# Expert blocks of a gated attention and MoE layer: rows loaded by quarters of columns and turned in 32x32 squares on VectorE, in place of a transpose on PE

**Profile.** One profiled execution on the slowest core, in us unless ns is written; L12 is line 12 of the kernel. 1 busy time (PEld: TensorE's weight loads), 2 busy tenths in 40 slices (PEclk: granted clock), 3 DMA queues, 4 the chain that ended last, 5 costly groups with the idle time before them and its releaser, 6 DMA issues.

```text
span 314.1 us, 7669 instructions
## 1 busy us (share of the span) xinstructions
PE 304.9 (97%) x2017; PEld 245.5 (78%) x2017; DVE 240.9 (77%) x806; ACT 216.8 (69%) x439; POOL 187.7 (60%) x188
## 2 busy tenths in 40 slices
PE   7899999999999999999999999999999999999996
PEld 7656565757566675755648999989999999999996
DVE  4977569899989999888998778995555555587775
ACT  2688587585757758571552778769888888788761
POOL 5146143188787878858472787877776555555450
PEclk9999999999999999999999999999999999999999
DMA  6886341011110111102043314333333222583844
GB/s 166 250 229 214 109 137 33 0 53 43 35 50 29 60 42 46 47 12 84 17 122 77 79 54 124 93 88 115 102 107 98 73 72 73 175 243 100 257 133 134
DMA packets 40957, 31.20 MB, mean 99 GB/s; under 512 B 5660, under 2 KB 36945, under 8 KB 40917
## 3 DMA queue, kind: packets, MB, share of 16 engines
q1 hardware_dynamic: 35456, 21.88, 25.2%
q0 software_dynamic: 4192, 8.44, 8.0%
q10 hardware_dynamic: 1268, 0.40, 0.6%
HBM read 16.95 MB, written 11.88 MB: 92 GB/s over the span
## 4 chain that ended last, share of the span: by engine, by line
PE 79%; DVE 8%; ACT 4%; issue 4%; DMA 3%; ACTq 1%; SPq 1%; DVEq 0%
PE B_o L933 18%; PE B_o L867 17%; PE B_uv L922 17%; PE B_S L849 5%; PE B_o L876 4%; PE B_uv L839 3%; PE B_uv L831 3%; ACT s_rel L662 3%; PE B_m L892 2%; DMA gb<-L_attn_beta 2%; PE B_xT L823 2%; PE B_m L804 2%; DVE K L1391 2%; DMA th_v<-y 1%; PE B_m L886 1%
## 5 line engine op out<-in xcount | busy, mean ns | idle before, releaser
L568 POOL DMA_INDIRECT y<-u,xb x67 | 67.5, 1008 | 41.9 <-ACT u L695 29.9
L528 POOL DMA_INDIRECT slots<-rows,pos x64 | 68.2, 1066 | 18.1 <-issue 17.8
L933 PE MATMUL B_o<-W2s,K 128*128 x568 | 75.9, 277 | 1.6 <-DVE acc L1192 0.8
L933 PEld LDWEIGHTS B_o<-W2s,K 128*128 128x128 f32 x568 | 69.0, 192 | 3.2 <-issue 2.9
L867 PE MATMUL B_o<-K,v 128*128 128x512 f32 x128 | 60.4, 598 | 0.0
L922 PE MATMUL B_uv<-xbT,t 128*128 128x128 f32 x288 | 38.0, 275 | 0.0
L867 PEld LDWEIGHTS B_o<-K,v 128*128 128x128 f32 x128 | 22.6, 190 | 17.9 <-issue 17.4
L684 ACT ACTIVATE t<-W1s 128x644 f32 x36 | 26.5, 738 | 14.2 <-DVE yd L1397 13.0
L849 PE MATMUL B_S<-qk 128*128 128x512 f32 x64 | 34.2, 616 | 1.3 <-DVE qk L1158 0.3
L922 PEld LDWEIGHTS B_uv<-xbT,t 128*128 128x128 f32 x288 | 35.0, 192 | 0.5 <-issue 0.5
L1391 DVE TENSOR_TENSOR K<-B_uv,t 128x512 f32<-128x512 f32 x36 | 24.6, 687 | 13.0 <-PE B_uv L922 13.0
(11 more groups left out here) (239 smaller groups left out, 634.3 us busy)
## 6 DMA issues: line engine op xcount, KB each, us to landing
xb<-slots SPq DMA_DIRECT2D x71, 65.0 KB, 1.9
x_all<-L_attn_x SPq DMA_DIRECT2D x8, 256.0 KB, 2.9
W1s<-L_ffn_W SPq DMA_DIRECT2D x1, 2048.0 KB, 9.3
rows<-rows SPq DMA_DIRECT2D x8, 256.0 KB, 2.6
x_all<-y SPq DMA_DIRECT2D x4, 512.0 KB, 4.5
out<-acc SPq DMA_DIRECT2D x7, 256.0 KB
y<-u,xb POOLq DMA_INDIRECT x67, 2.6
slots<-rows,pos POOLq DMA_INDIRECT x64, 2.3
```

What stands on the lines that cost most here:

```text
L528: pool.indirect_dma_start(out=slots, out_offset=bass.IndirectOffsetOnAxis(ap=pos[:, q % 2, c:c + 1], axis=0), in_=rows[:, q % 2, c // T, c ...
L568: pool.indirect_dma_start(out=y2, out_offset=bass.IndirectOffsetOnAxis(ap=xb[:, k, D:D + 1].bitcast(u32), axis=0), in_=yb[:, k, :], in_off ...
L933: last = nc.tensor.matmul(B_y[n % 2], hT[:, n % 2, c * P:(c + 1) * P], W2s[:, bass.ds(w + c * D, D)], start=(c == 0), stop=(c == T - 1))
```

**Timings so far.**

- median of 3 runs: 315.55 us (315.35 to 316.78)
- profiled execution: 315.86 us, its span 314.1 us
- PE, PE weight load busy: 97%, 78%
- VectorE, ScalarE, GpSimd busy: 77%, 69%, 60%
- granted TensorE clock: 1.00
- largest DMA queue (the one SyncE feeds): 35,456 packets, 21.88 MB, 25.2% of 16 engines
- chain that ended last: PE 79%, VectorE 8%, ScalarE 4%, DMA 3%

**Computes.**

```python
# x: (8, 512, 128); attention part first, then the expert part on its output
x = x + attn(layernorm(x))                # gated attention, squared relu scores
# ffn: 8 experts, F = 512, top 2 of 8 for every one of the 4096 rows
xn = (x - mu) * rsqrt(var + eps) * gamma + beta
probs = softmax(xn @ Wr + br)
scores, idx = top_k(probs, 2)
full_e = relu(xn @ W1_e + b1_e) @ W2_e + b2_e
c_e = relu(b1_e) @ W2_e + b2_e
x = x + residual(x) + sum_k scores_k * (full[idx_k] - c[idx_k] + sum_e c_e)
```

**Patch.** The table of slots stays as it was. A block is loaded by five transfers in place of one: four quarters of columns, 128 rows x 32 values each, which go to 32 partitions each, so that partition 32i + r holds, for the rows r, 32 + r, 64 + r and 96 + r of the block, the columns of quarter i; and one for the two last words of each row, into a tile of its own (`xw`). VectorE then turns each 32x32 square, which gives the block with columns on partitions and rows in order. ScalarE reads that from SBUF. The transpose on PE and its two PSUM tiles go.

```diff
+Q = 32
+LOADS = T + 1
...
-        B_T = (B_xT[:, 0:P], B_S[:, 0, 0:P])
...
-        xb = sb("xb", [P, NSLOT, RW])
+        xb = sb("xb", [P, NSLOT, T, Q])
+        xw = sb("xw", [P, NSLOT, RW - D])
+        xr = sb("xr", [P, 2, D])
...
-            return 16 * (n // NSLOT + 1)
+            return 16 * LOADS * (n // NSLOT + 1)
...
             def load_block(n):
                 k = n % NSLOT
                 row = sp.value_load(row_tab[0:1, n:n + 1], min_val=0, max_val=SLOTS - P)
-                sp.dma_start(xb[:, k, :], slots[bass.ds(row, P), :]).then_inc(blk_loaded[k], 16)
+                rows_of_block = slots[bass.ds(row, P), :]
+                for i in range(T):
+                    sp.dma_start(xb[i * Q:(i + 1) * Q, k, :, :],
+                                 rows_of_block[:, i * Q:(i + 1) * Q].rearrange("(j r) a -> r j a", r=Q)).then_inc(blk_loaded[k], 16)
+                sp.dma_start(xw[:, k, :], rows_of_block[:, D:]).then_inc(blk_loaded[k], 16)
...
             def block_input(n):
-                act.wait_ge(xbT_ps, n + 1)
+                act.wait_ge(xr_ready, n + 1)
                 after(act, h_ps, n - 1)
-                nc.scalar.activation(xbT[:, n % 2, :], B_T[n % 2], ACT.Identity, bias=fb_col[:, :],
+                nc.scalar.activation(xbT[:, n % 2, :], xr[:, n % 2, :], ACT.Identity, bias=fb_col[:, :],
                                      scale=fg_col[:, :]).then_inc(xbT_ready, 1)
...
-            def block_rows(n):
-                te.wait_ge(blk_loaded[n % NSLOT], loads_of(n))
-                after(te, xbT_ready, n - 1)
...
-                nc.tensor.transpose(B_T[n % 2], xb[:, n % NSLOT, 0:D], ident[:, :]).then_inc(xbT_ps, 1)
...
+            def block_rows(n):
+                dve.wait_ge(blk_loaded[n % NSLOT], loads_of(n))
+                after(dve, xbT_ready, n - 1)
+                nc.vector.transpose(xr[:, n % 2, :], xb[:, n % NSLOT, :, :].rearrange("p j a -> p (j a)")).then_inc(xr_ready, 1)
```

More of the change, by code:

```diff
@@ L271, in build_layer @@
         blk_stored = [sem(f"blk_stored{n}") for n in range(NSLOT)]
-        xbT_ps, xbT_ready = sem("xbT_ps"), sem("xbT_ready")
+        xr_ready, xbT_ready = sem("block_rows_turned"), sem("xbT_ready")
         h_ps, h_ready = sem("h_ps"), sem("h_ready")
@@ L568, in put @@
                 pool.indirect_dma_start(
-                    out=y2, out_offset=bass.IndirectOffsetOnAxis(ap=xb[:, k, D:D + 1].bitcast(u32), axis=0),
+                    out=y2, out_offset=bass.IndirectOffsetOnAxis(ap=xw[:, k, 0:1].bitcast(u32), axis=0),
                     in_=yb[:, k, :], in_offset=None, bounds_check=ROWS * TOPK - 1,
@@ L695, in weighted @@
                 nc.scalar.activation(yb[:, n % NSLOT, :], yd[:, n % 2, :], ACT.Copy,
-                                     scale=xb[:, n % NSLOT, D + 1:D + 2]).then_inc(y_ready, 1)
+                                     scale=xw[:, n % NSLOT, 1:2]).then_inc(y_ready, 1)
             scaled_x(0)
@@ L991, in _ @@
                     transpose_x(n)
-                if a == BATCH - 1:
-                    block_rows(0)
-                    block_rows(1)
                 attend(a, q, (3,))
@@ L1010, in _ @@
                     hidden(n)
-                if n + 2 < NBLK:
-                    block_rows(n + 2)
                 if n >= 1:
@@ L1414, in owners @@
                     dve.wait_ge(blk_loaded[n % NSLOT], loads_of(n))
-                ts(owner_i[:, :], xb[:, k:k + NLAST, D:D + 1].rearrange("p n a -> p (n a)").bitcast(i32), 1, None,
+                ts(owner_i[:, :], xw[:, k:k + NLAST, 0:1].rearrange("p n a -> p (n a)").bitcast(i32), 1, None,
                    ALU.arith_shift_right).then_inc(owner_step, 1)
@@ L1481, in _ @@
                     xT_rest(n, q)
+                if a == BATCH - 1:
+                    block_rows(0)
+                    block_rows(1)
                 gate(a, q)
@@ L1498, in _ @@
                     hidden_relu(n)
+                if n + 2 < NBLK:
+                    block_rows(n + 2)
                 if n == 2:
```

**Predicted.** SyncE's issuing was taken to bound the kernel: 158.5 + 71 x 2.5 = 336 us, plus 14 us other issues gives 350, plus 5 + 17 + 8 us gives 380. The forecast was 378 us, between 348 and 412.

**Outcome.** New time over old: 1.395, so slower.

| | before | after |
|---|---|---|
| median | 315.6 us (315.17 to 316.98, 10 runs) | 440.66 us (438.18 to 442.59, 10 runs) |
| ratio | | 1.395, 95% interval 1.391 to 1.398 |
| span of the profiled execution | 314.1 us | 440.8 us |
| packets on SyncE's DMA queue | 35,456 | 76,352 |

The change makes the kernel 125 us slower. The page of the kernel after: busy shares, granted clock in 40 slices, SyncE's DMA queue and the chain that ended last.

The account below looks back on a forecast made before the run.

Parts of the forecast that it names:

- SyncE's issues as the pace of the blocks: Block loads: five issues take SyncE 2.5 us per block, above the 1.8 us PE would want, so SyncE sets the pace.
- the price of an issue: SyncE's block loads: each of four extra issues costs at least 0.33 + 0.03 us, on top of 1.1 us per block.
- The other work of SyncE: Between the blocks, SyncE also issues zeroed tails, copied rows and results of six batches: some 14 us.
- The lead of 16 blocks: Block loads: SyncE's 16 slots of lead over the compute engines are eaten up at 2.5 us per block.
- The tail: After the last load at 350 us: landing 5 us, some nine blocks 17 us, last additions and stores 8 us.
- PE's 7.8 us: PE's block step: removing the transpose, 0.11 us in each of 71 blocks, is worth 7.8 us at most.
- a turn that "mostly fits": VectorE's block step: a 128x128 turn of about 0.3 us mostly fits beside 0.29 + 0.69 us in a 1.89 us period.
- The rival that the small packets are slow in the DMA engines: Block loads, rival posed with the experiments: 640 small packets per block in place of 128 cost the time; no chance given.

Follow-up runs that it names:

- the turn alone: The changed kernel with one load per block as before, VectorE's turn kept, column quarters not exchanged (result not the reference's): 320.64 us, ratio 1.017.

**Why the prediction was wrong.**

The direction was right and the size was not: 378 us forecast, between 348 and 412, and 440.7 us measured against 315.6 before. The mechanism was right too, SyncE's issues as the pace of the blocks; the price of one issue was too low.

**The main cause is SyncE, which issues five transfers per block in place of one, at 3.17 us per block, where the compute engines need 1.8 to 1.9 us.** With the block's one load cut into five by rows, the transpose left on PE and the packets half as many as in the changed kernel (37,799 against 76,352 on SyncE's queue), the kernel took 439.4 us, within 1.3 us of it. Five issues alone are enough for the loss. That the two times are so near is partly luck: an undisturbed block takes 3.25 us there, and the long issues told of below add 8.8 us less. With the turn on VectorE and one load per block, which leaves out the exchange of the column quarters, it took 320.6 us.

**The step that failed is the price of an issue.** The forecast took an extra issue at 0.36 us, its own duration (0.33) and a register move (0.03), and called that a lower bound, but built its sum on it. The starts of the four quarters are 0.50 us apart, with 0.32 us of issue in each. In the 0.18 us between, the trace has two instructions of SyncE on the transfer's own line, a register operation of 37 ns and a move of 29 ns, and the steps from one to the next. Four times 0.14 us, 1.18 in place of 1.1 us from the last issue of a block to the first of the next, and 2.54 rounded down to 2.5 make 3.17 us per block where 2.5 was used. From the first load to the last that is 46 us (70 x 3.17 + 1.99 against 71 x 2.5) of the 59 us by which the last load came later than forecast (409 against 350 us).

The kernel before already had several issues in a row, the loads of the last results:

```profile
306.73 1.76 SPq L431 DMA_DIRECT2D v<-y  x4
```

Their starts are (1.76 - 0.43) / 3 = 0.44 us apart, with fixed addresses, and the last issue of the four is 0.43 us long. With 0.44 in place of 0.36 the forecast's own sum gives about 406 us (158.5 + 71 x 2.86 + 14 + 30), 35 us short in place of 63. Two issues in a row with an address known only at run time, as in the changed kernel, did not occur on SyncE before, so the 0.50 us could be read in none of its rows.

The Trainium skill, in Perfetto Trace Analysis, "DMA Instruction — HWDGE (DVE, Sync)", has the profiler's window of a DMA issue end when the sequencer is free for the next instruction, with the data movement outside it. The trace agrees for what it shows: SyncE's next issue comes long before the 1.7 us in which a quarter lands. The same page, "What 'DMA-bound' means", names the issuing engine's track, solid with DMA slices, as a way to be bound; here SyncE hardly ever waits while its queue takes 22.6% of the 16 DMA engines. The track isn't solid, though: the five issues are 1.6 of the 3.17 us (4 x 0.316 + 0.352), and instructions for addresses and row numbers fill the rest.

**The other work of SyncE was taken about right, and one part was not seen.** The forecast had 14 us for zeroed tails, copied rows and results; the traces give 13 (9.3 + 1.5 + 2.4). Another 14 us are pauses: ten of the 355 issues take 0.4 to 1.5 us longer, 10.7 us in all (2.77 us in place of 1.81 for four quarters at 337.4 us), and the rest is in gaps of 0.35 us every 23 us or so. Each of the ten long issues overlaps one of the eleven 16 KB packets that the profile has on a queue of the kind "instruction" (q8) in that time, such as the one at 337.42 us that took 1.36 us. With packets of 520 bytes and the same five issues, long issues add only 1.9 us, beside twelve such packets. No run changed these fetches, so what causes the pauses stays open.

**The lead of 16 blocks is eaten up: right.** VectorE waits for the loads from early on, 102 us in all; the bias sum of block 24 came 34 us later than before. The forecast didn't see that the first result load stands behind block load 62 in SyncE's order and is wanted at VectorE's step 52: all compute engines stood still from 355 to 384 us. That adds nothing to the end here, since SyncE went on, and VectorE later waited 10.7 us for the last results all the same. It is most of the cost when SyncE is only a little too slow: with two issues per block and the turn (the exchange of the quarters left out), the kernel took 331.2 us, 10.6 us more than with one issue (320.6 us). VectorE's wait at step 52 was 10.6 us there and 1.6 us with one issue.

**The tail: right.** 30 us were forecast from the last load to the end, for the results of batch 5, nine blocks and the last additions. It was 31 us (409.4 to 440.8). About 3 us of that are clock: after the wait the next 32 matmul passes of the chain take 6.7 us (2.07 + 1.71 + 1.71 + 1.17), at a granted clock of 0.50, where they take 3.6 us later on at 1.00. The forecast had no term for that. Its 17 us for nine blocks became 17.5 us (414.95 to 432.4) with these 3 us inside, so part of the agreement is luck.

**PE's 7.8 us and a turn that "mostly fits": only half right.** The pace of a block did fall from 1.89 to 1.78 us where nothing else held it, and the turn took 0.31 us, as estimated. The Trainium skill, in VectorE: DVE Perf Modes, "The three transpose paths", has 311 ns for a 128x128 turn in bf16, and in 32x32 squares only; the trace has the same 311 ns for this one in fp32. But with the turn alone the kernel got slower by 4.9 us. Moving two turns forward, from behind the last routing to behind the relu of block 1, brought it to 317.1 us, 1.2 us over the kernel before that was run beside it. What eats the rest of the gain is argued and not tested: where VectorE builds the second block table it is busy 18.1 of 20 us with the two turns forward (19.3 without moving them, 16.1 before), and at the end it waits 4.8 us for results, 3.0 us before. A share averaged over 1.89 us of the quiet stretch hid both places.

The rival that the small packets are slow in the DMA engines fell too: 512 packets of 128 bytes in one transfer, with one issue beside it, took 336.4 us, 5.2 us over the same with one 512-byte packet for each row. Longer issues (0.38 and 0.37 us for the two of a block, against 0.33 for both) are 6.0 us of SyncE's time over 71 blocks.

**What to carry to other kernels.**

Price a transfer by the distance between the starts of issues on its queue, not by the duration of one (here 0.50 us against 0.32), and compare issues per step times that distance with the step (here 3.17 us against 1.9). Look at what else stands behind those issues in the same program: with two issues per block a result load that counted on the lead cost 9 us, though no block was ever late. When work moves to another engine, look for the places where that engine is full or late, not at its mean: two turns of 0.3 us behind a chain of routing cost 3.7 us.

**What the runs showed of the hardware.**

- One issue on SyncE hardly grows with the packets in it: 0.32 us for 128 packets of 128 bytes, 0.33 us for 128 of 520 bytes, 0.38 us for 512 of 128 bytes. Twice the packets, with the same bytes, took the DMA engines only a quarter more time: 25.2% of 314 us are 79 us of the 16 engines before, 22.6% of 441 us are 100 us after.
- A wait of PE can cost twice. With the turn on VectorE and one load per block PE waited 2.06 us, worked 1.4 us, and was granted 0.50 of the clock from 176 to 178 us, 1.2 in place of 2.4 GHz; with the two turns forward the mean clock of that kernel is 1.00. The waits of about 1 us in every block of the changed kernel did not do that from 280 to 320 us, where the granted clock is 1.00. The Trainium skill, in TensorE: Matmul & The Clock Gate, "What's actually happening", says that the default state is throttled and activity releases it. The 24 us of the changed kernel without any matmul, all at 0.50, agree.
- The same turn in 32x32 squares took 0.27 to 0.31 us on VectorE, and ScalarE took 0.49 us to read its result from SBUF where it took 0.44 us from PSUM.
